# Adding the bias of the last five output blocks in the PSUM eviction instead of by matmul

## The diff under test

For the last five blocks (20 to 24) no bias matmul is done. Their first product starts the PSUM accumulation, and VectorE adds the bias while it takes the block out of PSUM (`sum_logits`, ordered among the last `split_low`s), where ScalarE copied it before. The bias is loaded repeated over 128 partitions, four blocks of it into `wrec_sb` and the last into `wide_last`. The staging memory goes from 9 to 7 pairs, and the first four stores are queued four loads earlier. The three-row bias now has 20 blocks, and its load four transfers instead of five.

```diff
...
-BIAS_P, BIAS_N = NBLK, NCOL
+SUM_BLOCKS = 5
+FIRST_SUM = NBLK - SUM_BLOCKS
+BIAS_P, BIAS_N = FIRST_SUM, NCOL
...
 QUARTER = P // QUARTERS
-BIAS_COLS = NBLK // QUARTERS * NCOL + LAST_COLS
+BIAS_COLS = FIRST_SUM // QUARTERS * NCOL
...
-STAGE, PAIRS = 9, -(-NBLK // 2)
+STAGE, PAIRS = 7, -(-NBLK // 2)
 LAST_SINGLES = NBLK - 3
...
-STORE_BEFORE = {E_UNITS + 36 + 4 * p: p for p in range(4)}
-assert NBLK % QUARTERS == 1 and ROWS == P and TILE_IDS <= P and HI % 2 == 0 and TAIL < PARTS
+STORE_BEFORE = {E_UNITS + 32 + 4 * p: p for p in range(4)}
+WIDE_BEFORE = E_UNITS + 16
+assert FIRST_SUM % QUARTERS == 0 and FIRST_SUM % 2 == 0 and ROWS == P and TILE_IDS <= P and HI % 2 == 0 and TAIL < PARTS
 assert SEQ < RETR_WEIGHT and TOPK < RETR_WEIGHT
...
          + (3 * 4 + 4 * 2) * 2 * ROWS + 2 * HI * ROWS)
-SPARE = EARLY - 4 * (EXTRA * 2 * HID + 3 * 2 * NCOL + 2 * HID + 5 * KT * ROWS) - 2 * (BIAS_COLS + 3 * BIAS_N) - 4 * (KT * ROWS + HID)
+SPARE = EARLY - 4 * (EXTRA * 2 * HID + 3 * 2 * NCOL + 2 * HID + 5 * KT * ROWS) - 2 * (BIAS_COLS + 3 * BIAS_N) - 4 * (KT * ROWS + HID + LAST_COLS)
...
-def build(nc, ids, emb, w_rec, b_rec, w_gate, b_gate, w_proj, b_proj, out):
+def build(nc, ids, emb, w_rec, b_rec, w_gate, b_gate, w_proj, b_proj, b_wide, out):
     bias_dram = nc.dram_tensor("bias_dram", (3, BIAS_P * BIAS_N), BF16, kind="Internal").ap()
...
             user_row = sb("user_row", [P, HID], F32, later)
+            wide_last = sb("wide_last", [P, LAST_COLS], F32, later)
             retr_t = sb("retr_t", [P, KT, ROWS], F32, later)
...
         gate_rows = wgate_sb.rearrange("p (s k) n -> p s (k n)", k=2)
-        rec_rows = wrec_sb.rearrange("p (s k) n -> p s (k n)", k=2)
-        staged = [stage[:, s, :] for s in range(3)] + [gate_rows[:, s, :] for s in range(4)] + \
-            [rec_rows[:, s, :] for s in range(2)]
+        staged = [stage[:, s, :] for s in range(3)] + [gate_rows[:, s, :] for s in range(4)]
+        wide_bias = [wrec_sb[:, i, :] for i in range(SUM_BLOCKS - 1)] + [wide_last]
...
         block_taken = sem("block_taken")
+        wide_loaded = sem("wide_loaded")
+        block_summed = sem("block_summed")
...
                 s = first // 2 % STAGE
-                sp.wait_ge(block_taken, first + blocks)
+                if first < FIRST_SUM:
+                    sp.wait_ge(block_taken, first + blocks)
+                else:
+                    sp.wait_ge(block_summed, first + blocks - FIRST_SUM)
                 half, cols = first % 2, sum(block_cols(n) for n in range(first, first + blocks))
...
                              staged[s][:, half * NCOL:half * NCOL + cols]).then_inc(stored[s], 16)
+            def load_wide():
+                sp.wait_ge(wrec_low_ready, 2)
+                sp.dma_start(wrec_sb[:, :, :].rearrange("p k n -> p (k n)"), b_wide[:, 0:KT * HID])\
+                    .then_inc(wide_loaded, 16)
+                sp.dma_start(wide_last[:, :], b_wide[:, KT * HID:]).then_inc(wide_loaded, 16)
...
                 else:
+                    if step == WIDE_BEFORE:
+                        load_wide()
                     if step in STORE_BEFORE:
...
                 act.wait_ge(bias_stored, 16)
-                whole = bias_dram[:, 0:(NBLK - 1) * NCOL].rearrange("j (n c) -> j n c", c=NCOL)
+                whole = bias_dram.rearrange("j (n c) -> j n c", c=NCOL)
                 for r in range(QUARTERS):
-                    act.dma_start(bias_row[QUARTER * r:QUARTER * r + 3, 0:NBLK // QUARTERS * NCOL],
+                    act.dma_start(bias_row[QUARTER * r:QUARTER * r + 3, :],
                                   whole[:, r::QUARTERS, :]).then_inc(bias_loaded, 16)
-                act.dma_start(bias_row[0:3, NBLK // QUARTERS * NCOL:], bias_dram[:, (NBLK - 1) * NCOL:ITEMS])\
-                    .then_inc(bias_loaded, 16)
...
                         split_high(E_UNITS + w)
-                take_logits(n)
+                if n < FIRST_SUM:
+                    take_logits(n)
...
                 nc.vector.tensor_copy(parts[:, 2, :], whole).then_inc(bias_ready, 1)
+            def sum_logits(n):
+                s, half, cols = n // 2 % STAGE, n % 2, block_cols(n)
+                dve.wait_ge(unit_used, E_UNITS + (n + 1) * KT // 2)
+                if n == FIRST_SUM:
+                    dve.wait_ge(wide_loaded, 32)
+                if half == 0:
+                    dve.wait_ge(stored[s], 16 * (n // 2 // STAGE))
+                nc.vector.tensor_tensor(staged[s][:, half * NCOL:half * NCOL + cols], logits[n % 8][:, 0:cols],
+                                        wide_bias[n - FIRST_SUM][:, 0:cols], ALU.add).then_inc(block_summed, 1)
...
             mix_rest(KT - 1)
-            for u in range(E_UNITS + PARTS - 1, UNITS):
+            for u in range(E_UNITS + PARTS - 1, E_UNITS + 2 * FIRST_SUM + PARTS + 1):
                 split_low(u)
+            for n in range(FIRST_SUM, NBLK):
+                if n > FIRST_SUM and 2 * n + PARTS < W_UNITS:
+                    split_low(E_UNITS + 2 * n + PARTS)
+                sum_logits(n)
+                if 2 * n + PARTS + 1 < W_UNITS:
+                    split_low(E_UNITS + 2 * n + PARTS + 1)
...
-                for n in range(first, NBLK if first + QUARTERS == NBLK - 1 else first + QUARTERS):
+                for n in range(first, first + QUARTERS):
                     if n >= len(logits):
...
-            pe.wait_ge(bias_loaded, 16 * (QUARTERS + 1))
+            pe.wait_ge(bias_loaded, 16 * QUARTERS)
             add_bias(0)
             for n in range(NBLK):
-                if n % QUARTERS == QUARTERS // 2 and n + QUARTERS // 2 < NBLK - 1:
+                if n % QUARTERS == QUARTERS // 2 and n + QUARTERS // 2 < FIRST_SUM:
                     add_bias(n + QUARTERS // 2)
+                if n >= FIRST_SUM:
+                    pe.wait_ge(block_taken, n - len(logits) + 1)
                 cols, to = block_cols(n), logits[n % 8][:, 0:block_cols(n)]
...
                     w_high, w_low = (part[:, u % PARTS, t * cols:(t + 1) * cols] for part in (high, low))
-                    nc.tensor.matmul(to, mix_high[:, k, :], w_high, start=False, stop=False)
+                    nc.tensor.matmul(to, mix_high[:, k, :], w_high, start=k == 0 and n >= FIRST_SUM, stop=False)
                     nc.tensor.matmul(to, mix_high[:, k, :], w_low, start=False, stop=False)
...
     b_proj = np.zeros((BIAS_P, BIAS_N), x["L0_rec_proj_b"].dtype)
-    b_proj.reshape(-1)[:ITEMS] = x["L0_rec_proj_b"]
+    b_proj.reshape(-1)[:] = x["L0_rec_proj_b"][:FIRST_SUM * NCOL]
+    b_wide = np.ascontiguousarray(np.broadcast_to(x["L0_rec_proj_b"][FIRST_SUM * NCOL:], (P, ITEMS - FIRST_SUM * NCOL)))
     shared = {
...
         "b_gate": np.ascontiguousarray(x["L0_rec_gate_b"].reshape(KT, P).T), "w_proj": w_proj,
-        "b_proj": b_proj,
+        "b_proj": b_proj, "b_wide": b_wide,
     }
...
```

## What the kernel has to compute

```python
mask = (sequence_ids != 0)[..., None]                    # 1024 x 200
gathered = item_embeddings[jnp.clip(sequence_ids - 1, 0)]  # 12500 x 512 table
seq_emb = jnp.where(mask, gathered, 0.0)
denom = jnp.maximum(mask.sum(axis=1), 1).astype(seq_emb.dtype)
pooled = seq_emb.sum(axis=1) / denom
user_rep = pooled @ W_rec.T + b_rec
retrieved = item_embeddings[retrieved_indices].mean(axis=1)  # 50 items
concat = jnp.concatenate([user_rep, retrieved], axis=1)
gate = jax.nn.sigmoid(concat @ gate_W.T + gate_b)
fused = gate * user_rep + (1.0 - gate) * retrieved
logits = fused @ proj_W.T + proj_b                       # 1024 x 12500
return logits
```

## The kernel as it stood

| what | value |
|---|---|
| time, median of 3 runs (lowest to highest) | 203.74 us (203.68 to 203.9) |
| profiled execution: its time; span of the slowest core | 203.89 us; 202.1 us |
| TensorE matmul busy | 195.2 us (97%) |
| TensorE in each 10 us of 140 to 190 us | 10.00 us busy, granted clock 1.00 |
| VectorE busy | 163.9 us (81%) |
| ScalarE busy | 159.1 us (79%) |
| DMA: share of the 16 engines in slices 2 to 36 of 40 | 0.9 or more |
| DMA: rate in slices 28 to 34 of 40 | 317 to 345 GB/s |
| load of 512 KB of projection weights, issue to landing | 18.2 to 18.7 us |
| chain that ended last | PE 86%, DVE 9%, issue 1%, DMA 1% |

### Its profile

One profiled execution on the slowest core, in us unless ns is written; L12 is line 12 of the kernel. 1 busy time (PEld: TensorE's weight loads), 2 busy tenths in 40 slices (PEclk: granted clock), 3 DMA queues, 4 the chain that ended last, 5 costly groups with the idle time before them and its releaser, 6 DMA issues.

```text
span 202.1 us, 2982 instructions; the slowest of 8 cores (201.6 to 202.1 us)
## 1 busy us (share of the span) xinstructions
PE 195.2 (97%) x1104; PEld 156.1 (77%) x1104; DVE 163.9 (81%) x219; ACT 159.1 (79%) x218; POOL 1.4 (1%) x9
## 2 busy tenths in 40 slices
PE   7988899999999999999999999999999999999993
PEld 2376768788888888888888889878788787878882
DVE  5999988988899779987778544887888888887860
ACT  4999989977777788968777357588989898898961
POOL 2000000000000000000000000000000000000000
PEclk9999999999999999999999999999999999999998
DMA  2999999999999999999999999999999999998332
GB/s 37 317 301 296 358 329 297 315 346 336 333 329 322 315 346 308 331 326 309 317 345 322 330 345 341 330 319 317 337 316 330 345 304 337 286 414 280 148 132 101
DMA packets 17207, 61.38 MB, mean 304 GB/s; under 512 B 2172, under 2 KB 2831, under 8 KB 16936
## 3 DMA queue, kind: packets, MB, share of 16 engines
q1 hardware_dynamic: 17022, 61.03, 91.9%
q10 hardware_dynamic: 170, 0.15, 0.3%
HBM read 54.70 MB, written 6.48 MB: 303 GB/s over the span
## 4 chain that ended last, share of the span: by engine, by line
PE 86%; DVE 9%; issue 1%; DMA 1%; ACT 0%; DVEq 0%
PE psum L752 44%; PE psum L881 12%; PE psum L885 11%; PE psum L882 11%; DVE lo_word L573 4%; DVE hi_word L563 3%; PE psum L864 2%; PE psum L853 2%; PE psum L741 2%; DVE lo_word L589 2%; DMA raw_ids<-ids 1%; PE psum L776 1%; PE psum L839 0%; PE psum L838 0%; PE psum L847 0%
## 5 line engine op out<-in xcount | busy, mean ns | idle before, releaser
L607 DVE TENSOR_TENSOR low<-raw,high 128x1024 fp32r<-128x1024 f32 x81 | 98.8, 1221 | 6.7 <-ACT high L409 5.8
L409 ACT ACTIVATE high<-raw 128x1024 fp32r<-128x1024 f32 x81 | 85.8, 1059 | 21.4 <-PE psum L752 15.5
L752 PE MATMUL psum<-high,weight 128*128 128x512 f32 x196 | 53.0, 390 | 0.2 <-DVE weight L594 0.2
L752 PE MATMUL psum<-low,weight 128*128 128x512 f32 x196 | 52.7, 389 | 0.0
L752 PEld LDWEIGHTS psum<-high,weight 128*128 128x128 f32 x196 | 36.6, 188 | 8.2 <-ACT counts L378 0.7
L752 PEld LDWEIGHTS psum<-low,weight 128*128 128x128 f32 x196 | 36.8, 188 | 7.6
L881 PE MATMUL psum<-high,weight 128*128 128x512 f32 (+1 forms) x100 | 39.2, 392 | 0.0
L885 PE MATMUL psum<-high,weight 128*128 128x512 f32 (+1 forms) x100 | 38.5, 385 | 0.0
L882 PE MATMUL psum<-low,weight 128*128 128x512 f32 (+1 forms) x100 | 38.5, 385 | 0.0
L607 DVE TENSOR_TENSOR low<-raw_extra,high 128x1024 fp32r<-128x1024 f32 (+1 forms) x18 | 20.8, 1155 | 6.3 <-ACT high L409 5.9
L601 DVE CAST weight<-counts 128x256 fp32r<-128x256 uint8 x47 | 13.6, 290 | 11.2 <-ACT high L409 11.0
(11 more groups left out here) (79 smaller groups left out, 92.4 us busy)
## 6 DMA issues: line engine op xcount, KB each, us to landing
raw<-emb SPq DMA_DIRECT2D x49, 512.0 KB, 17.1
raw<-w_proj SPq DMA_DIRECT2D x32, 512.0 KB, 18.7
raw_extra<-w_proj SPq DMA_DIRECT2D x16, 512.0 KB, 18.2
logits<-stage SPq DMA_DIRECT2D x5, 512.0 KB, 15.7
wgate_sb<-w_gate SPq DMA_DIRECT2D x1, 2048.0 KB, 20.4
logits<-wgate_sb SPq DMA_DIRECT2D x4, 512.0 KB, 16.6
wrec_sb<-w_rec SPq DMA_DIRECT2D x1, 1024.0 KB, 24.2
logits<-wrec_sb SPq DMA_DIRECT2D x2, 512.0 KB, 10.4
```

Of the source, the lines that this page charges most:

```text
L409: nc.scalar.activation(high[:, u % PARTS, 0:width(u)], raw_of(u)[:, 0:width(u)], ACT.Copy).then_inc(high_ready, 1)
L607: nc.vector.tensor_tensor(low[:, u % PARTS, 0:width(u)], raw_of(u)[:, 0:width(u)], high[:, u % PARTS, 0:width(u)].bitcast(F32), ALU.subtract)\
L752: last = nc.tensor.matmul(to, weight[:, u % PARTS, t, which, :], part[:, u % PARTS, t * HID:(t + 1) * HID], start=tile == 0 and part is hi ...
```

## Timing with the edit

Change in run time: +0.13%.

| | before | changed |
|---|---|---|
| time, median (22 runs each) | 203.69 us | 203.95 us |
| ratio, 95% interval | | 1.0013 (1.0007 to 1.0019) |
| profiled execution: time; longest span | 203.89; 202.1 us | 203.64; 201.3 us |
| profiled execution: shortest span of a core | 201.6 us | 200.9 us |
| page: instructions; PE matmuls; ACT; DVE | 2982; 1104; 218; 219 | 2979; 1099; 213; 224 |

The forecast was 203.2 us with a range of 202.9 to 203.7 us; the measured 203.95 us lies above it, 0.26 us above the kernel before. But the cores' spans are shorter by 0.7 to 0.8 us in the profiled execution. What lengthens the time again lies behind the matmuls.

What follows compares the result with a forecast made beforehand. TensorE was taken to set the time in the projection, so only what leaves or starves its stream moves the end. From 203.74 us, minus 0.60 for bias matmuls, plus 0.05 for the last eviction: 203.2 us, range 202.9 to 203.7 us.

Steps and rivals of the forecast that it cites:

- The group costs 0.6 us: Ahead of block 18 in the projection: removing the five bias matmuls from TensorE's stream saves 1.06 - 0.45 = 0.6 us.
- Thin, but no stall: VectorE takes over five evictions; the low part of block 23's second unit is ready 0.4 us before its matmul, not 1.5.
- They still come in time: Last weight loads, despite 1.16 MB (about 3.5 us) of added bias transfers, land at 186 us, before their split after 193 us.
- Sum: 203.74 - 0.60 + 0.05 = 203.2 us: Whole kernel: 0.60 us saved by the bias matmuls, 0.05 us lost by the last eviction on VectorE, giving 203.2 us.
- The strongest way to the other side: Blocks 22 to 24: VectorE evictions of 0.9 us plus waits delay low parts over 1 us; 204.2 us (slower by over 0.2%: 0.14).

## Review

### Why the prediction was wrong

**The main cause.** The change takes five bias matmuls out of TensorE's program, and with them the instructions that carried the waits for free PSUM banks. In their place stand five separate waits at the heads of blocks 20 to 24: 70 wait instructions of their own in TensorE's program where there were 65. All were satisfied, each took 0.05 us in the trace, and TensorE lost no time at them: the last matmul starts at 197.7 to 197.9 us with them and at 197.7 to 198.0 us with one attached wait in their place. But with them the last fetch of TensorE's instructions (one DMA packet of 16 KB that takes 0.9 to 1.7 us) no longer comes at one place in the program. In the kernel before it came at 192.6 to 193.3 us on all 16 cores seen. In the changed kernel it came at four different times from 193.7 to 203.1 us. At 199.35 us, and in variants of it at 199.4 to 199.8 us, it sat on one DMA engine ahead of eight rows of the last store, which landed 3.2 to 3.4 us after its issue and not about 2 us; that core's span was 202.4 to 202.6 us and not 201.1 us. At 202.7 us and later it came after the span; in the two traces with such a fetch in which the longest span was not that of a long core, the time was 2.3 and 2.8 us above it where 1.8 us is usual. One or the other, a long core or a time over 2.1 us above the longest span, was found in nearly every execution of the changed kernel.

Two runs show it from both sides. With the five waits put alone into the kernel before, the fetch scattered, a core was 1.2 us or more behind its neighbour of equal clock in all eight executions (0.5 us at most in eleven without them), and the time was 214.73 beside 213.45 us, both at granted clocks of 0.93 to 0.96. The changed kernel with one wait in place of the five, attached to a matmul, had the fetch at one place (193.5 to 194.3 us) on all eight cores and took 203.33 us beside 203.97 us (ratio 0.9963, 0.9948 to 0.9979), or beside 203.79 us when the four executions in which that chip's kernel before had long cores of its own are left out.

**"The group costs 0.6 us": right.** From the last matmul of block 17 to the second of block 18 it is now 0.46 us and was 1.06 us, and the last matmuls start 0.6 us earlier.

**"Thin, but no stall": right.** VectorE's eviction of 512 columns was estimated at 0.7 us and took 0.69 us; the last one was put at 0.4 us and took 0.38 us, against 0.35 us on ScalarE. The tightest low part was 0.9 us ahead of its matmul, not 0.4 us; this wait does not bind either way.

**"They still come in time": right.** This was said of the last loads of weights, in spite of 1.16 MB of repeated bias. TensorE never waited for their parts, and without that load the kernel took 204.25 us, no less than the 204.08 us with it. Its 3.5 us of added transfers were reckoned at 330 GB/s; the profile page of the kernel before has 304 to 345 GB/s in those slices, not 317 to 345, which changes nothing in the estimate.

**"Sum: 203.74 - 0.60 + 0.05 = 203.2 us": wrong.** Both of its terms were near the truth (the 0.60 us measured 0.60 us, the 0.05 us 0.03 us); the step that failed is a third term, which it put at nothing without a reason: that what follows the last eviction is the same constant for every core and execution. It left out what the change adds to TensorE's program, the five waits. Read in the diff, they looked free because they are satisfied, and their own 0.05 us each is hidden. Their cost is at the end, through the fetch: 203.95 us where the sum gives 203.2 us and the changed kernel with one wait took 203.33 us. The matmuls taken out with the waits still in (no added load, ScalarE evicting) took 204.20 us beside 203.72 us.

**"The strongest way to the other side": not that one.** It was to be evictions of 0.9 us on VectorE and low parts that come late. The evictions took 0.69 us, and TensorE never waited for a low part. That its 204.2 us lies near the measured 203.95 us is chance.

**Theories that fell.** Added DMA traffic fell with the run without the load. A lower clock during the matmuls fell with the trace: the long core's last matmul began at 197.92 us, that of another at 197.88 us. A mere shift of the program fell too: ten instructions fewer in the kernel before left the fetch where it was, at 1138 to 1142 weight loads and waits. The missing bias matmuls in themselves fell with one wait in place of the five: the fetch was back at one place, behind 1137 to 1143 weight loads and waits.

**What stays open.** The runs show that separate waits near the place of the fetch scatter it, not by what mechanism, and not how many it takes. The one wait was put into block 19, in place of a wait already satisfied; the runs do not show whether it would do as well at the head of block 20. The link between a fetch after the span and a longer time rests on two traces, and not on a run that moved the one alone. In two other traces with such a fetch a long core was there as well, and the time was 1.8 us above its span. 88 more waits in an earlier stage, of which 44 became instructions, brought the fetch 2.0 us or more ahead of the last matmul's start and away from the last store on every traced core, but took 212.24 us beside 212.26 us, at a mean clock of 0.945 beside 0.949; what the gain is at equal clock is not settled. And why the kernel before had long cores in 4 of 16 executions on one chip, and in none of 37 on another, is not known. That the packet holds TensorE's instructions is read from its size and rhythm: nine in the span, and in the kernel before the last two start 110 to 119 weight loads apart, each load with its matmul, so 220 to 238 instructions; all in all TensorE has 1104 loads, 1104 matmuls and 65 waits, 253 for each of nine packets. The page "Runtime: NRT & Kernel Launch" of the Trainium skill, section "Instruction fetch mechanics", has refills in blocks of 16 KiB, 256 instructions, each sequencer with a DMA queue of its own. The packet's size and the 253 agree. It also calls the cost of crossing a block mostly hidden; the traces agree where the fetch came among the matmuls (TensorE was busy 5.00 of 5.00 us from 190 to 195 us on a core whose fetch was at 193.9 us), but where the ninth met the last store the core's span was 1.2 to 1.5 us longer.

### What to carry to other kernels

When an instruction leaves an engine's program, ask where its waits go: put one in place of a wait that is already satisfied, rather than as waits of their own. When cores with the same last matmul differ by a microsecond in span, or time minus span varies, look at the instruction queue's packets in the last microseconds before anything else, and keep the last fetch well ahead of the last store. One execution's trace can miss this altogether; the spans of all cores in all executions showed it.

### What was not expected of the hardware

- Five satisfied waits lengthened a kernel by about 1 us (214.73 beside 213.45 us, at a lowered clock), and in the changed kernel the last matmul started no later for them (197.7 to 197.9 us with five, 197.7 to 198.0 us with one).
- The place of a fetch in the program varied from core to core also earlier in the kernel before: the third to fifth fetches started up to 12 us apart on different cores, in the item stage, where a separate wait stands in each unit. No cost of it shows: the five cores whose fourth fetch was at 76 to 79 us have spans of 201.6 to 202.2 us, the eleven others (66 to 70 us) 201.5 to 202.1 us.
